# Every SBUF buffer on a multiple of 64 bytes, and one front step of an interleaved attention stage put before its neighbour

## The chip, the cores and the metric

The kernel runs on one core of one Trainium2 chip. The metric is the device time of one execution in microseconds. Three executions of the kernel before took 1845.09, 1844.79 and 1844.08 us, median 1844.79.

## The reference

Input `x` is [8, 256, 256] (8 rows of 256 tokens, 256 channels), `ctx` has the same shape. Three blocks follow one another, each with a residual and a layer norm, all in fp32:

```
x = layernorm(x + attn(x))          # 16 heads, three branches with one gate
x = layernorm(x + xattn(x, ctx))    # 16 heads of 16, full softmax over 256
x = layernorm(x + ffn(x))           # 8 experts, every one computed for every token

# attn: q = rms(x W_cq) W_dq; keys: latent (causal), 64 selected tokens, window (causal)
#       rope on 64 of 96 dims; out = (g0 a1 + g1 a2 + g2 a3) W_proj
# ffn:  route = softmax(top-2 of x Wr, the other scores zero)
#       h = relu(x W1[e] + b1[e]);  y = sum_e route[e] * (h W2[e] + b2[e])
```

The selected tokens are the 64 with the largest `x W_imp`. The hidden width of an expert is 1024.

## The kernel before

**Two stages.** `attention_stage` handles the 8 rows one after the other: attention, then cross attention. `expert_stage` then handles the 2048 tokens of all rows for 8 experts. Engines are programmed separately, and every dependence is a semaphore that a line of the kernel names; there is no planner. The order on each engine is written out by hand.

**The attention stage.** The work of one row has three parts. `front(i)` makes queries, keys and values of row i from `xin`: 21 steps, numbered from 0, one per `yield`. `heads(i)` runs scores, softmax, transposes and values of the 16 heads. `cross(i, following)` runs projection, layer norm and the cross attention of row i, and near its end starts the first heads of row i+1. `interleave(main, side)` (L147) zips the generator of row i's heads and cross attention (main) with `front(i+1)` (side): after every main step, one front step, except after the main steps whose numbers stand in `BREATHERS` (L42). Each engine has its own generators, and the same `BREATHERS` goes for all that are interleaved: TensorE, VectorE, ScalarE, GpSimd. SP (the loads) is not interleaved; its waits are on semaphores of other steps. In row 7, which no row follows, the side is `expert_front`, which turns the first rows for the experts and makes the first router scores.

**Where the number 13 or 14 lands.** On TensorE a row's main part yields 4 times in `heads` and 4 times before the loop `for h in range(NH + 4)` of `cross`; on the three other engines it yields 5 and 4 times. So main step 14 is h = 6 of that loop on TensorE, and h = 5 on the others. What a step h holds:

- TensorE: for even h the scores of heads h and h+1 (`scores_x`), the turning of head h-3 (`turn_probs_x`), every fourth time the values.
- VectorE: for even h the scores with mask and maximum of head h (`scores_x`), the reciprocal of head h-1 (`denominators`), then head h+1's scores; some copies.
- ScalarE: the copy of head h-3's turned probabilities (for the heads that VectorE does not copy), the exponentials of head h.
- GpSimd: the normalising of head h-1 (`normalise_x`).

Front step 11 holds: on TensorE `queries(1, 1)` and `queries(1, 2)` (L1457); on ScalarE `nope(2)` and `absorbed(0)`, which free the banks of these two products; on VectorE `key_turn(1, 3)`, the sum of `cmp1` and `cmp2` (L1131), their row sum `rank` (L1133) and `sel` (L1135); on GpSimd `rope_sums(2)` (L601, L607).

**The expert stage.** fp32 operands are split into a high and a low part of fp32r, and each product is three matmuls: hi x hi, hi x lo, lo x hi (all through L2171). Experts go in four turns of two; expert e = 0 of a turn uses `w_hi0`, `w_lo0`, expert e = 1 uses `w_hi1`, `w_lo1`. Each expert has 4 steps of 512 tokens. `hidden(s)` (L2224) makes 8 blocks `ps_H`: 48 matmuls with the weights stationary and 512 columns of `x_hi` or `x_lo` moving. `outputs(s)` (L2247) makes 4 blocks `ps_Y`: 96 matmuls with `h_hi` or `h_lo` stationary and 256 columns of the weights moving. The order is hidden(0), hidden(1), outputs(0), hidden(2), outputs(1), ..., outputs(6), outputs(7). In all there are 1536 `ps_H` matmuls and 3072 `ps_Y` matmuls. ScalarE takes `ps_H` out, VectorE makes `h_hi`, GpSimd `h_lo`; VectorE also adds the outputs and the two split the next expert's weights.

**Where the buffers lie.** An SBUF buffer starts at the next multiple of 32 bytes in each partition. The arena (`Shared`, L210) starts at byte 1152, 18 x 64, and every offset in it is a multiple of 64: `x_hi`, `x_lo`, `w_hi0`, `w_lo0`, `w_raw`, `rot`, `qT`, `kT` and others. Behind it come `ident`, `r_raw`, `r_hi`, `r_lo` and `b_r`; `b_r` is 32 bytes long, and what follows starts 32 past a multiple of 64, until another short buffer turns that round. In the attention stage the buffers `xin`, `cin`, `xT`, `cT`, `pa`, `qx`, `kx`, `vx` lie on a multiple of 64, and among those that do not are `w_proj`, `wx_q`, `wx_k`, `wx_v`, `wx_o`, `latT`, `sm`, `pr`, `pT_sb`, `oT`, `x1`. The expert stage reuses that space: `w_hi1` starts at 122720, `w_lo1` at 139104, `h_sb` at 155488, `h_hi` at 163680, `h_lo` at 196448. All five are 32 past a multiple of 64.

Of the kernel before, what the change touches and what calls it, by code (L numbers as in the profile page):

```python
# [7 lines left out]
F32 = mybir.dt.float32  # L8
# [7 lines left out]
P = 128  # L16
# [22 lines left out]
LOW = -3.0e38  # L39
MASK_FILL = -1.0e8  # L40

BREATHERS = (5, 9, 13)  # L42
HEAD_START = 2
VECTOR_TURNS = (1, 5, 9, 13, 14, 15)
ATT_SCALE = 1.0 / float(np.sqrt(np.float32(QK)))
# [26 lines left out]
class Signal:  # L72


    def __init__(self, sem, per, base=0):
        self.sem, self.per, self.base = sem, per, base
# [70 lines left out]
def interleave(main, side):  # L147
# [5 lines left out]
    for n, _ in enumerate(main):  # L153
        if n not in BREATHERS:
            next(side, None)
# [51 lines left out]
EARLY = 3  # L207


class Shared:  # L210


    def __init__(self, nc, ctx):
        base = -(-nc.sbuf_base // 32) * 32
        ctx.enter_context(nc.sbuf_tensor("arena", [P, 30208], F32))

        def put(name, at, shape, dt=F32):

            return nc.alloc_sbuf_tensor_at(name, shape, dt, offset=base + at)


        self.w_qd = put("w_qd", 0, [P, 4, HW])
        self.w_kw = put("w_kw", 8192, [P, NC, 3, HW])
        self.w_ks = put("w_ks", 20480, [P, NC, 3, HW])
        self.w_vw = put("w_vw", 32768, [P, NC, HW])
        self.w_vs = put("w_vs", 36864, [P, NC, HW])
        self.x_hi = put("x_hi", 0, [P, NC, NTOK], F32R)
        self.x_lo = put("x_lo", 16384, [P, NC, NTOK], F32R)
        self.big = put("big", 32768, [P, 2, TILES * NE * NE])


        self.rot = put("rot", 40960, [P, 2, NH, P])
        self.qT = put("qT_sb", 57344, [P, NH, T])
        self.kT = put("kT_sb", 73728, [QK, NH, KEEP + T])
        self.v1 = put("v1_sb", 94208, [P, NT, HW])
        self.vw = put("vw_sb", 98304, [P, NT, HW])
        self.vs = put("vs_sb", 102400, [KEEP, HW])
        self.w_raw = put("w_raw", 40960, [P, 4, 1024])
        self.w_hi0 = put("w_hi0", 57344, [P, 4, 1024], F32R)
        self.w_lo0 = put("w_lo0", 73728, [P, 4, 1024], F32R)  # L240
        self.small = put("small", 90112, [P, 6, TILES * NE])
        self.turned = put("turned", 94208, [NE, NTOK])
        self.b2 = put("b2_sb", 32768, [P, NE, C])
        self.b1 = put("b1_sb", 102400, [P, NE, NHT])
        self.rt = put("route_t", 102656, [P, NE, TILES])
        self.lower8 = put("lower8", 103168, [P, NE, NE])
        self.st = put("st2", 103424, [P, TILES, 6])
        self.mv = put("mv2", 103808, [P, TILES, 2])
        self.ve = put("ve2", 103936, [P, TILES])
        self.rstd = put("rstd2", 104000, [P, TILES])  # L250
        self.half = put("half2", 104064, [P, TILES])


        self.x2 = put("x2", 104448, [P, TILES, C])

        def sb(name, shape, dt=F32):
            return ctx.enter_context(nc.sbuf_tensor(name, shape, dt))

        self.ident = sb("ident", [P, P])
        self.r_raw = sb("r_raw", [P, NC, NE])  # L260
        self.r_hi = sb("r_hi", [P, NC, NE], F32R)
        self.r_lo = sb("r_lo", [P, NC, NE], F32R)
        self.b_r = sb("b_r", [P, NE])
# [9 lines left out]
def attention_stage(nc, outer, block, sh, w):  # L273

    ctx = ExitStack()
    with ctx:
        def sb(name, shape, dt=F32):
            return ctx.enter_context(nc.sbuf_tensor(name, shape, dt))

        def sem(name):  # L280
            return outer.enter_context(nc.semaphore(name))
# [21 lines left out]


        w_first = sb("w_first", [P, NC, PA])
        w_imp = sb("w_imp", [P, NC, 1])
        w_qd, w_kw, w_vw, w_ks, w_vs = sh.w_qd, sh.w_kw, sh.w_vw, sh.w_ks, sh.w_vs
        w_q = w_qd[0:QL, :, :]
        w_dv = w_qd[:, 0, :]
        w_proj = sb("w_proj", [P, 4, C])  # L310
        wx_q = sb("wx_q", [P, NC, C])
        wx_k = sb("wx_k", [P, NC, C])
# [1528 lines left out]
def expert_stage(nc, outer, block, sh, ends, w, out):  # L1841

    ctx = outer
    if True:
        def sb(name, shape, dt=F32):
            return ctx.enter_context(nc.sbuf_tensor(name, shape, dt))

        def sem(name):
            return ctx.enter_context(nc.semaphore(name))
# [21 lines left out]
        x2, x_hi, x_lo, w_raw, ident = sh.x2, sh.x_hi, sh.x_lo, sh.w_raw, sh.ident  # L1871
        small, scT, b1, b2 = sh.small, sh.turned, sh.b1, sh.b2
        w_hi = (sh.w_hi0, sb("w_hi1", [P, 4, 1024], F32R))
        w_lo = (sh.w_lo0, sb("w_lo1", [P, 4, 1024], F32R))
        h_sb = sb("h_sb", [P, 4, CH])
        h_hi = sb("h_hi", [P, 2, NHT, CH], F32R)
        h_lo = sb("h_lo", [P, 2, NHT, CH], F32R)
# [452 lines left out]
```

## Time and profile before

| what | value |
|---|---|
| median of three runs | 1844.79 us |
| the profiled execution | 1846.41 us |
| its span | 1844.3 us |
| mean granted TensorE clock | 0.988 |
| busy: VectorE, ScalarE, GpSimd | 1271.9, 886.3, 1043.4 us |
| attention stage, until the first expert matmul | 1116.17 us |

The profiled execution took 1.6 us more than the median of the runs; 2.1 us of it lie around the span. A busy time is the time in which an engine had an instruction in work; matmuls overlap one another, so the busy time of a group of matmuls is longer than the time that the group adds to the span. The spacing of matmuls is read from their starts. In the timeline a row gives the start, the time in work, engine, line, operation, output and inputs (for a matmul the moving operand stands first, then the stationary one), partitions and shape, how many were merged, and in brackets the idle time of the engine before it with what ended it.

### The profile page before, as it was taken

How to read it: one execution, taken by the hardware profiler on the slowest of the kernel's cores; microseconds unless marked ns; L12 is line 12 of the kernel's file. 1: busy time of each engine (PE TensorE's matmuls, PEld its weight loads, DVE VectorE, ACT ScalarE, POOL GpSimd, SP SyncE). 2: the span in 40 equal slices, each digit the busy share in tenths (PEclk: the TensorE clock that was granted, in tenths of full speed). 3: DMA queues.
4: the chain of work that ended last, by engine and by line, in shares of the span. 5: the costliest groups of instructions: out<-in, count | busy, mean ns of one | idle time of the engine just before them, and what ended most of it. 6: DMA issues, size and time to landing. Idle time of an engine off the chain costs nothing. (4 is left out here: it accounts for less than half of the span.)

```text
span 1844.3 us, 34047 instructions
## 1 busy us (share of the span) xinstructions
PE 1742.1 (94%) x11512; PEld 1350.0 (73%) x11512; DVE 1271.9 (69%) x4103; ACT 886.3 (48%) x2835; POOL 1043.4 (57%) x1451
## 2 busy tenths in 40 slices
PE   7899999999999999999999989999999999999998
PEld 4565665665765765756656647999999989998998
DVE  4668868868868867777788657755655565557556
ACT  1665856846846936937847763222222132213221
POOL 2454654745745735735636547656665576648553
PEclk9999999999999999999999979999999999999999
DMA  5000000000000000000000101100110001010001
GB/s 171 7 1 7 7 8 7 2 7 7 2 8 7 2 7 7 2 7 7 2 7 1 48 1 46 41 30 1 46 47 1 24 23 46 1 47 1 1 1 46
DMA packets 24669, 33.91 MB, mean 18 GB/s; under 512 B 5104, under 2 KB 20976, under 8 KB 24368
## 3 DMA queue, kind: packets, MB, share of 16 engines
q1 hardware_dynamic: 24496, 31.73, 5.3%
q8 instruction: 93, 1.52, 0.3%
q14 instruction: 80, 0.66, 0.1%
HBM read 29.62 MB, written 2.10 MB: 17 GB/s over the span
## 5 line engine op out<-in xcount | busy, mean ns | idle before, releaser
L1957 POOL TENSOR_TENSOR h_lo<-h_sb,h_hi 128x512 fp32r<-128x512 f32 x256 | 361.9, 1440 | 111.5 <-DVE h_hi L2132 111.5
L2003 ACT ACTIVATE h_sb<-ps_H,b_sb 128x512 f32<-128x512 f32 x256 | 176.2, 688 | 513.2 <-PE ps_H L2171 491.9
L621 POOL TENSOR_TENSOR pr<-pr,rden 128x128 f32<-128x128 f32 (+2 forms) x768 | 307.8, 435 | 120.0 <-DVE rden L1186 120.0
L830 ACT ACTIVATE pr<-sm,nmx 128x128 f32<-128x128 f32 (+2 forms) x768 | 311.5, 410 | 36.7 <-DVE nmx L1205 36.5
L2132 DVE CAST h_hi<-h_sb 128x512 fp32r<-128x512 f32 x256 | 232.0, 923 | 139.2 <-ACT h_sb L2003 138.5
L2171 PE MATMUL ps_Y<-w_hi,h_lo 128*128 128x256 f32 x1024 | 288.0, 281 | 0.0
L2171 PE MATMUL ps_Y<-w_hi,h_hi 128*128 128x256 f32 x1024 | 288.0, 281 | 0.0
L2171 PE MATMUL ps_Y<-w_lo,h_hi 128*128 128x256 f32 x1024 | 287.8, 281 | 0.0
L656 POOL TENSOR_TENSOR pr<-pr,rden 128x256 f32<-128x256 f32 x256 | 157.0, 634 | 190.6 <-DVE rden L1186 189.6
L1197 DVE CUSTOM_DVE_ANT_0 sm<-ps_S,cmask 128x128 f32<-128x128 f32 (+2 forms) x768 | 191.5, 308 | 35.2 <-PE ps_S L1392 19.7
L2171 PE MATMUL ps_H<-x_hi,w_hi 128*128 128x512 f32 x512 | 201.0, 393 | 1.9 <-POOL w_lo L663 1.9
L2171 PE MATMUL ps_H<-x_lo,w_hi 128*128 128x512 f32 x512 | 200.9, 392 | 0.0
L2171 PE MATMUL ps_H<-x_hi,w_lo 128*128 128x512 f32 x512 | 200.8, 392 | 0.0
L2171 PEld LDWEIGHTS ps_Y<-w_lo,h_hi 128*128 128x128 f32 x1024 | 194.5, 190 | 1.3
L2171 PEld LDWEIGHTS ps_Y<-w_hi,h_hi 128*128 128x128 f32 x1024 | 194.5, 190 | 1.2
L2171 PEld LDWEIGHTS ps_Y<-w_hi,h_lo 128*128 128x128 f32 x1024 | 194.5, 190 | 0.0
L883 ACT ACTIVATE pr<-sm,nmx 128x256 f32<-128x256 f32 x256 | 128.1, 502 | 90.3 <-DVE nmx L1312 89.8
L1616 PE MATMUL ps_T<-ident,pr 128*128 128x128 f32 (+1 forms) x1024 | 135.3, 275 | 21.8 <-POOL pr L621 7.3
L1616 PEld LDWEIGHTS ps_T<-ident,pr 128*128 128x128 f32 (+1 forms) x1024 | 109.7, 133 | 53.5 <-issue 36.7
L2114 DVE SCALAR_TENSOR_TENSOR x<-ps_Y,route_t,x 128x256 f32<-128x256 f32 x128 | 59.7, 480 | 126.0 <-PE ps_Y L2171 125.3
L830 ACT ACTIVATION_READ_ACCUMULATOR pr<-sm,nmx 128x1 f32 x768 | 146.5, 191 | 0.0
L1966 POOL TENSOR_TENSOR w_lo<-w_raw,w_hi 128x1024 fp32r<-128x1024 f32 x28 | 68.5, 2447 | 136.2 <-DVE w_hi L2121 136.2
(245 smaller groups left out, 3390.9 us busy)
## 6 DMA issues: line engine op xcount, KB each, us to landing
w_raw<-in_W SPq DMA_DIRECT2D x16, 1024.0 KB, 6.2
xin<-in_x SPq DMA_DIRECT2D x8, 256.0 KB, 3.1
cin<-in_ctx SPq DMA_DIRECT2D x8, 256.0 KB, 2.7
w_kw<-in_wink SPq DMA_DIRECT2D x2, 768.0 KB, 6.8
w_ks<-in_selk SPq DMA_DIRECT2D x2, 768.0 KB, 9.8
out<-x SPq DMA_DIRECT2D x3, 512.0 KB, 3.4
b_sb<-in_b SPq DMA_DIRECT2D x1, 1024.0 KB, 4.6
w_qd<-in_dq SPq DMA_DIRECT2D x1, 576.0 KB, 4.9
```

Source lines behind the costliest of these rows:

```text
L621: last = pool.tensor_tensor(p_, p_, rden[:, h % 2, n:n + 1].to_broadcast([P, width]), ALU.mult)
L656: last = pool.tensor_tensor(p_, p_, rden[:, h % 2, q:q + 1].to_broadcast([P, T]), ALU.mult)
L830: last = act.activation(pr[:, h % PR_SLOTS, a:a + width], sm[:, h % 2, a:a + width], ACT.Exp, bias=nmx[:, h % 2, n:n + 1], scale=ATT_SCALE ...
L883: last = act.activation(prx[:, h % PR_SLOTS, T * q:T * q + T], smx[:, h % 2, T * q:T * q + T], ACT.Exp, bias=nmx[:, h % 2, q:q + 1], scale ...
L1197: ins = dve.tensor_tensor_reduce(out=sm[:, h % 2, a:a + width], in0=ps(f)[:, off:off + width], in1=cmask[:, m:m + width], scale=1.0, scala ...
L1616: last = pe.transpose(ps(f)[0:width, dst:dst + P], p[:, a:a + width], ident[:, :])
L1957: pool.tensor_tensor(h_lo[:, s % 2, ht, :], h_sb[:, ht % 4, :], h_hi[:, s % 2, ht, :].bitcast(F32), ALU.subtract).then_inc(lo_sb.sem, 1)
L1966: pool.tensor_tensor(w_lo[nxt][:, s % 4, :], w_raw[:, s % 4, :], w_hi[nxt][:, s % 4, :].bitcast(F32), ALU.subtract).then_inc(w_split.sem, 1)
L2003: ins = act.activation(h_sb[:, ht % 4, :], pst[plan.bank(f)][:, :], ACT.Relu, bias=b1[:, 2 * i + s // NCH, ht:ht + 1])
L2114: dve.scalar_tensor_tensor(x2[:, tile, :], pst[plan.bank(f)][:, 0:C], rt[:, 2 * i + s // NCH, tile:tile + 1], x2[:, tile, :], ALU.mult, AL ...
L2132: dve.tensor_copy(h_hi[:, s % 2, ht, :], h_sb[:, ht % 4, :]).then_inc(hi_sb.sem, 1)
L2171: return pe.matmul(out_, lhsT, rhs, start=start, stop=stop)
```

## The change

A helper `placed` allocates a buffer; where the next multiple of 32 is not one of 64, it allocates a gap of 32 bytes ahead. All three `sb` helpers (Shared, attention stage, expert stage) go through it. The arena starts on a multiple of 64 already and stays. No instruction is added or removed by it. `BREATHERS` goes from (5, 9, 13) to (5, 9, 14): front step 11, which came after main step 14, comes after main step 13; all other front steps stay where they are.

```diff
-BREATHERS = (5, 9, 13)
+BREATHERS = (5, 9, 14)
...
+LINE = 64
+
+
+def placed(nc, ctx, name, shape, dt=F32):
+
+    gap = -(-(-nc.sbuf_base // 32) * 32) % LINE
+    if gap:
+        ctx.enter_context(nc.sbuf_tensor(f"{name}_gap", [P, gap // 4], F32))
+    return ctx.enter_context(nc.sbuf_tensor(name, shape, dt))
...
         def sb(name, shape, dt=F32):
-            return ctx.enter_context(nc.sbuf_tensor(name, shape, dt))
+            return placed(nc, ctx, name, shape, dt)
```

The last hunk stands three times, in `Shared`, `attention_stage` and `expert_stage`.

## Rows read from the trace of the kernel before

**Rows 1.** The page: busy time of the engines; the chain that ended last, by line.

```profile
PE 1742.1 (94%) x11512; PEld 1350.0 (73%) x11512; DVE 1271.9 (69%) x4103; ACT 886.3 (48%) x2835; POOL 1043.4 (57%) x1451
...
PE ps_Y L2171 19%; PE ps_H L2171 19%; PE ps_S L1392 2%; ACT pr L830 1%; PE ps_O L1392 1%; POOL w_lo L663 0%; PE ps_T L1616 0%; DVE sm L1197 0%; ACT pr L883 0%; DVE sm L1306 0%; PE ps_S L1728 0%; POOL pr L656 0%; PE ps_T L1728 0%; PE ps_X L1392 0%; DVE x L2093 0%
```

**Rows 2.** Stretches: length, engines' busy time, granted clock, DMA share, GB/s.

```profile
258.66:390.34 131.68, 123.19 (x854) 84.10 (x850) 102.48 (x435) 87.13 (x320) 74.19 (x143) 1.00 0.02 6
1060.00:1070.00 10.00, 6.69 (x37) 4.33 (x34) 6.13 (x21) 5.08 (x14) 2.45 (x3) 0.88 0.00 0
1070.00:1080.00 10.00, 8.74 (x35) 6.13 (x36) 6.26 (x28) 6.11 (x20) 4.73 (x8) 0.50 0.00 0
1080.00:1090.00 10.00, 10.00 (x56) 4.80 (x55) 3.84 (x23) 5.22 (x16) 3.16 (x6) 0.76 0.01 2
1299.00:1478.00 179.00, 179.00 (x1152) 162.63 (x1151) 106.52 (x136) 44.06 (x64) 109.77 (x72) 1.00 0.07 24
```

**Rows 3.** Timeline of TensorE, even expert: hidden(0), outputs(0), hidden(2) begin.

```profile
1299.21 0.39 PE L2171 MATMUL ps_H<-x_hi,w_hi 128*128 128x512 f32 x1
...
1320.98 0.28 PE L2171 MATMUL ps_Y<-w_hi,h_hi 128*128 128x256 f32 x1
...
1332.18 0.40 PE L2171 MATMUL ps_H<-x_hi,w_hi 128*128 128x512 f32 x1
```

**Rows 4.** Timeline of TensorE, odd expert: hidden(6), outputs(5), hidden(7) begin.

```profile
1421.63 0.40 PE L2171 MATMUL ps_H<-x_hi,w_hi 128*128 128x512 f32 x1
...
1432.84 0.28 PE L2171 MATMUL ps_Y<-w_hi,h_hi 128*128 128x256 f32 x1
...
1444.35 0.40 PE L2171 MATMUL ps_H<-x_hi,w_hi 128*128 128x512 f32 x1
```

**Rows 5.** Groups by line: count, busy us, mean ns of one, idle before, releaser.

```profile
L1217 DVE COPY pT_sb<-ps_T 128x512 f32<-128x512 f32 x64 | 42.7, 667 | 15.7 <-PE ps_T L1616 15.7
L1217 DVE COPY rot<-ps_T 128x512 f32<-128x512 f32 x64 | 42.1, 658 | 0.2 <-issue 0.2
...
L1392 PE MATMUL ps_O<-cT_sb,wx_q 128*128 128x256 f32 x64 | 15.2, 381 | 0.7 <-ACT cT_sb L712 0.7
...
L1392 PE MATMUL ps_S<-wx_v,cT_sb 128*128 128x256 f32 x64 | 15.1, 379 | 0.0
```

**Rows 6.** Timeline of TensorE, row 1, around the moved step.

```profile
296.43 0.60 PE L1728 MATMUL ps_S<-ident,pr 128*128 128x128 f32 x4
297.75 1.13 PE L1392 MATMUL ps_S<-kx_sb,qx_sb 32*128 32x256 f32 x8 [0.72 <-issue]
298.81 0.66 PE L1728 MATMUL ps_T<-ident,pr 128*128 128x128 f32 x4
299.30 1.88 PE L1392 MATMUL ps_S<-w_qd,latT_sb 96*128 96x512 f32 x4
301.54 0.63 PE L1728 MATMUL ps_S<-ident,pr 128*128 128x128 f32 x4 [0.35 <-DVE mx L1306]
...
304.54 0.70 PE L1392 MATMUL ps_S<-w_qd,latT_sb 96*128 96x512 f32 x1 [0.35 <-DVE pr L1007]
```

**Rows 7.** Timeline of VectorE, same stretch.

```profile
297.21 0.15 DVE L1186 RECIPROCAL rden<-den 128x2 f32<-128x2 f32 x1
...
299.74 0.97 DVE L1135 TENSOR_SCALAR sel<-rank 128x2 f32<-128x2 f32 x1
300.63 0.41 DVE L1306 CUSTOM_DVE_ANT_0 sm<-ps_S,sm 128x256 f32<-128x256 f32 x1
```

**Rows 8.** Timeline of GpSimd, same stretch.

```profile
295.49 1.18 POOL L656 TENSOR_TENSOR pr<-pr,rden 128x256 f32<-128x256 f32 x2 [2.97 <-DVE rden L1186]
297.44 2.03 POOL L656 TENSOR_TENSOR pr<-pr,rden 128x256 f32<-128x256 f32 x2 [0.77 <-DVE rden L1186]
299.43 1.26 POOL L601 TENSOR_TENSOR rot<-pr 128x512 f32<-128x512 f32 x1
```

**Rows 9.** Line L1135 (`sel`) alone: duration min/median/max, first and last start.

```profile
L1135 DVE TENSOR_SCALAR sel<-rank x8: 403/970/976, 48.0 to 961.4; 128x2 f32<-128x2 f32 x8
```

**Rows 10.** Waits of TensorE from 126.98 to 1049 us: total, times, longest.

```profile
PE ps_T L1616 <- DVE pT_sb L1217: 6.1, 8, 1.7
```

More of the change, by code:

```diff
@@ L277, in sb @@
         def sb(name, shape, dt=F32):
-            return ctx.enter_context(nc.sbuf_tensor(name, shape, dt))
+            return placed(nc, ctx, name, shape, dt)
         def sem(name):
@@ L1845, in sb @@
         def sb(name, shape, dt=F32):
-            return ctx.enter_context(nc.sbuf_tensor(name, shape, dt))
+            return placed(nc, ctx, name, shape, dt)
         def sem(name):
```

## The prediction

> **What bounds the kernel now.** I read the page's head and its chain first [rows 1]: TensorE is busy for 94% of the span, and two groups of one line, the hidden products (`ps_H`) and the output products (`ps_Y`) of the experts, hold 19% of the span each in the chain that ended last; no other line holds more than 2%. The table of stretches says the same by stage [rows 2]. A row of the attention stage lasts 131.68 us with TensorE busy for 123.19 of it, so it waits now and then. In a turn of two experts it is busy for all of the 179.00 us at granted clock 1.00 (the 2.4 GHz level), while VectorE has 106.52 and GpSimd 109.77. In the expert stage nothing but the spacing of the matmuls counts, and that is where the addresses can matter.
>
> **Part 1, addresses, TensorE in the expert stage.** The busy times of the groups overlap, so I take starts from the timeline. An even expert's weights lie in the arena (multiples of 64 before and after), an odd expert's in `w_hi1`, `w_lo1` (32 past one, before). `x_hi`, `x_lo` are in the arena; `h_hi`, `h_lo` lie 32 past one. So the trace holds both kinds of address side by side:
> - `ps_H`, even expert: moving and stationary operand on a multiple of 64. 96 matmuls from 1299.21 to 1320.98: 21.77/96 = 226.8 ns each [rows 3].
> - `ps_H`, odd: moving on, stationary off. 48 from 1421.63 to 1432.84: 233.5 ns [rows 4].
> - `ps_Y`, even: moving on, stationary (`h`) off. 96 from 1320.98 to 1332.18: 116.7 ns [rows 3].
> - `ps_Y`, odd: both off. 96 from 1432.84 to 1444.35: 119.9 ns [rows 4].
>
> At one column per cycle of 2.4 GHz, 512 columns take 213.3 ns and 256 take 106.7. What is over it: 13.5 (512, both on), 20.2 (512, stationary off), 10.0 (256, stationary off), 13.2 (256, both off). The second and third have the same kind of operands, and the excess halves with the columns, 20.2 to 10.0. So it goes with the columns, and the case that no row shows, 256 columns with both on, should have 13.5/2 = 6.7: 113.4 ns. Its bounds are 106.7 (no excess) and 116.7 (an aligned `h` gives nothing); I take 113.4, being the scaled row.
>
> After the change all four operands are on a multiple of 64. Of 1536 `ps_H` matmuls half are of odd experts: 768 x 6.7 = 5.1 us. Of 3072 `ps_Y`, 1536 even x (116.7 - 113.4) = 5.1, and 1536 odd x (119.9 - 113.4) = 10.0. Sum 20.2 us, all on the path, since TensorE has no idle time there. What is late next is not reached: TensorE's turn shrinks from 179 to about 174 us, GpSimd and VectorE need under 110 [rows 2]. Bounds of this term: `ps_Y` unchanged for an aligned `h` leaves 5.1 + 1536 x 3.2 = 10.0 us; no excess at all in `ps_Y` gives 5.1 + 15.4 + 20.3 = 40.8.
>
> The Trainium skill ("TensorE: Matmul & The Clock Gate", "Step-by-step: what each phase is for") says that the array reads stationary and moving operands through two separate ports, so that loading the next weights takes nothing from the running matmul. Rows 3 and 4 disagree: with the moving operand the same, 233.5 against 226.8 as the stationary one changes. By its "Back-to-back issue gap" a warm matmul takes N/2.4 plus 2.5 ns, an estimate of 109.2 ns for 256 columns; the sum by it is rival 2.
>
> **Addresses, everything else.** The attention stage's matmuls are plain fp32: the moving operand off (`wx_v`) takes 379 ns, the stationary one off (`wx_q`) 381, at 256 columns [rows 5]; the 2 ns, 64 times each, is 0.1 us. VectorE's copy from PSUM into the aligned `rot` takes 658 ns, into `pT_sb`, off, 667 [rows 5]; 64 x 9 ns = 0.6 us of an engine that is not the bound. I count both at nothing, between 0 and -1 us. The gaps add no instruction, semaphore or DMA, and the loads keep their sizes.
>
> **Part 2, the moved step.** One front step (number 11) goes before the main step that it followed, in seven rows. It has two `queries` products on TensorE, two copies on ScalarE, on VectorE a key copy and the three operations that end in `sel`, on GpSimd the two sums of `rope_sums(2)`. It issues no DMA, and nothing is moved on SP: its waits are on later steps. What it is moved past differs by engine, since TensorE's generator runs one step ahead: on TensorE the scores of heads 6 and 7 and the turning of head 3, on VectorE only head 4's reciprocal, on GpSimd head 4's normalising, on ScalarE head 5's exponentials. Row 1, by the rows:
> - TensorE idles 0.72 us before the scores of heads 6 and 7 (297.75), and 0.35 before turning head 4 (301.54) [rows 6]. After, the queries (1.88 us) fill the first gap, the scores start near 298.8, and turning head 3 ends near 300.4.
> - VectorE has no gap from 297.21 on [rows 7]: reciprocal, key copy, two operations on `cmp`, then `sel`, which takes 0.97 us beside GpSimd's rope sums (from 299.43) [rows 8]. In row 0, where it runs alone, it takes 403 ns [rows 9]. After, the sums run from 296.67 to 299.2, GpSimd is quiet when `sel` comes, and `sel` saves 0.57 us: the reciprocal comes near 300.0 instead of 297.21, the scores of head 6 near 300.1 instead of 300.63.
> - GpSimd then waits for that reciprocal: head 4's normalising starts near 300.2 and takes between 1.18 and 2.03 us [rows 8], so TensorE turns head 4 between 301.4 and 302.2, against 301.54.
> - The next queries wait for VectorE (0.35, at 304.54) [rows 6], which is up to 0.5 earlier.
>
> So a row wins up to 0.5 us or loses up to 0.66; I take -0.3, nearer the gain, because the end of the stretch hangs on VectorE: 7 x 0.3 = 2.1 us, bounds -3.5 and +4.6. In row 7 the step is the first router product; TensorE idles there repeatedly, so I count it at nothing, give or take 1 us.
>
> **The sum.** 20.2 + 2.1 = 22.3 us off the profiled execution's 1846.41 (span 1844.3) is 1824.1. The profiled one is 1.6 us above the median of three, so against 1844.79 it is 1822.5.
>
> **Rivals.**
> 1. *The address parity is not the cause.* Odd weights and `h` also lie higher in each partition than the arena; rows 3 and 4 cannot separate place from offset. For it: no other operation shows an effect [rows 5]. Against it: the excess ordered by how many operands are off, 13.5, 20.2 at 512 columns. Then only part 2 is left: 1842.7. 12%. The Trainium skill ("SBUF — State Buffer", "Specifications (TRN2)") gives lines of 16 bytes, of which 32 is a multiple; by that rule 32 past a multiple of 64 would cost nothing either, and rows 3 and 4 would need another reason.
> 2. *Aligned output products lose nearly all excess*, down to 109.2 instead of 113.4 ns: 3072 x 4.2 = 12.9 us more, 1809.6. Against it: even `ps_H`, aligned throughout, keeps 13.5 ns. 7%.
> 3. *Only the moving operand matters in `ps_Y`:* 10.0 + 2.1 gives 1832.7. Against it: the stationary one alone made `ps_H` slower. 10%.
> 4. *The moved step costs:* normalising head 4 takes 2.03, all seven rows lose 0.66: 4.6 instead of -2.1, 1829.2. 8%.
> 5. *Slower: the clock falls in the rows.* After waits of the kind that the moved step lengthens (TensorE may now stand from 300.4 to 302.2), the granted clock drops, as in row 7: 0.88, 0.50, 0.76 in three stretches of 10 us [rows 2], 8.6 us of full clock lost. It turns the sum over if it happens in three rows of seven (25.8 against 22.3): 1848; in all, 1882. Against it: the rows already hold waits up to 1.7 us [rows 10], at clock 1.00 [rows 2]. 3%.
>
> **How the numbers follow.** My forecast has the remaining 60%, its own range 1818 to 1827 (part 2's bounds, and `ps_Y` within 1 ns). Predicted 1822.5. The range runs from rival 2 (1809) over rivals 3 and 4 to 1837, where part 2 at its worst meets rival 3; outside are rivals 1 and 5, 15%. Under 0.2%, 3.7 us, a measurement of this kernel cannot tell a difference from none. Faster: 60 + 7 + 10 + 8, and a little of rival 1, is 0.86; the same 0.10 (rival 1); slower 0.04 (rival 5, and rival 1 with part 2 at its worst).
>
> **What would show it.** In the timeline after: `ps_H` of an odd expert at 226.8 ns like an even one, `ps_Y` at 113.4 in both, a turn of 174 us instead of 179. 116.7 in both would be rival 3, 233.5 and 119.9 unchanged rival 1. In a row: no idle time before the scores of heads 6 and 7, `sel` near 0.4 us, a wait for GpSimd or VectorE before turning head 4, and a row of 131.4 us instead of 131.7. A granted clock under 1.00 in rows 1 to 6 would be rival 5. Wrong altogether if the stretch before the experts grows by more than 5 us.

## The result, and the profile after

The changed kernel takes 1837.75 us in the median (1834.69 to 1841.49, 6 runs), the kernel before beside it 1845.59 (6 runs): ratio 0.9955 with a 95% interval of 0.9938 to 0.9971. That is 7.8 us less, where 22.3 were forecast; the time lies just above the forecast range (1809 to 1837). The profiled execution is the longest of the six, 1841.49 us, with a span of 1839.3. Line numbers are 11 higher than before.

The page: TensorE is as busy as before [rows 1].

```profile
PE 1743.4 (95%) x11512; PEld 1355.7 (74%) x11512; DVE 1268.5 (69%) x4103; ACT 886.5 (48%) x2835; POOL 1041.6 (57%) x1451
```

Stretches after (columns as in [rows 2]): one row of the attention stage, and a turn of two experts.

```profile
253.48:384.56 131.08, 123.33 (x850) 84.02 (x851) 101.06 (x436) 87.11 (x321) 73.85 (x143) 1.00 0.02 6
...
1294.34:1473.34 179.00, 179.00 (x1152) 163.88 (x1151) 109.05 (x136) 44.18 (x64) 109.91 (x72) 1.00 0.07 24
```

The row lasts 131.08 us instead of 131.68, with VectorE busy for 101.06 instead of 102.49. The turn was to shrink to 174 us and still fills 179 with matmuls. TensorE's timeline shows why; these rows answer to [rows 3] (even expert) and [rows 4] (odd expert).

```profile
1294.34 0.40 PE L2182 MATMUL ps_H<-x_hi,w_hi 128*128 128x512 f32 x1
...
1316.13 0.28 PE L2182 MATMUL ps_Y<-w_hi,h_hi 128*128 128x256 f32 x1
...
1327.64 0.40 PE L2182 MATMUL ps_H<-x_hi,w_hi 128*128 128x512 f32 x1
```

```profile
1417.32 0.40 PE L2182 MATMUL ps_H<-x_hi,w_hi 128*128 128x512 f32 x1
...
1428.23 0.28 PE L2182 MATMUL ps_Y<-w_hi,h_hi 128*128 128x256 f32 x1
...
1439.74 0.40 PE L2182 MATMUL ps_H<-x_hi,w_hi 128*128 128x512 f32 x1
```

Differences of starts over the counts (96, 96; 48, 96), beside those before:

| | forecast | before | after |
|---|---|---|---|
| `ps_H` even | 226.8 | 226.8 | 21.79/96 = 227.0 |
| `ps_H` odd | 226.8 | 233.5 | 10.91/48 = 227.3 |
| `ps_Y` even | 113.4 | 116.7 | 11.51/96 = 119.9 |
| `ps_Y` odd | 113.4 | 119.9 | 11.51/96 = 119.9 |

The hidden products of the odd experts do what was forecast (768 x 6.2 = 4.8 us won). The output products of the even experts became slower by about as much: three of an expert's four steps by 3.2 ns (1152 x 3.2 = 3.7 us lost), the fourth by 2.1 (384 x 2.1 = 0.8 us). That fourth step, outputs(3), stands behind the first hidden products of the odd expert, and took 11.31/96 = 117.8 ns before already, with the same operands as the other three. In the kernel before:

```profile
1387.61 0.28 PE L2171 MATMUL ps_Y<-w_hi,h_hi 128*128 128x256 f32 x1
...
1398.92 0.39 PE L2171 MATMUL ps_H<-x_hi,w_hi 128*128 128x512 f32 x1
```

The output products of the odd experts did not move. From the first matmul of this turn to that of the next it is 179.38 us before and 179.34 after.

What is won at an equal clock, is won in the rows. The timelines of TensorE, VectorE and GpSimd around the moved step, for the row of [rows 6 to 8]; this row begins 2.4 us later after (253.48) than before (251.09).

```profile
298.82 0.60 PE L1739 MATMUL ps_S<-ident,pr 128*128 128x128 f32 x4
299.38 1.98 PE L1403 MATMUL ps_S<-w_qd,latT_sb 96*128 96x512 f32 x4
301.29 1.13 PE L1403 MATMUL ps_S<-kx_sb,qx_sb 32*128 32x256 f32 x8
...
303.52 0.63 PE L1739 MATMUL ps_S<-ident,pr 128*128 128x128 f32 x4 [0.51 <-DVE mx L1317]
...
306.30 2.32 PE L1403 MATMUL ps_S<-w_qd,latT_sb 96*128 96x512 f32 x4
```

```profile
300.20 0.67 DVE L1142 TENSOR_TENSOR cmp<-cmp 128x512 f32<-128x512 f32 x1
...
301.63 0.40 DVE L1146 TENSOR_SCALAR sel<-rank 128x2 f32<-128x2 f32 x1
301.94 0.15 DVE L1197 RECIPROCAL rden<-den 128x2 f32<-128x2 f32 x1
```

```profile
299.03 1.28 POOL L612 TENSOR_TENSOR rot<-pr 128x512 f32<-128x512 f32 x1
300.26 1.75 POOL L618 TENSOR_TENSOR rot<-pr,rt 128x512 f32<-128x512 f32 x1
302.18 1.18 POOL L667 TENSOR_TENSOR pr<-pr,rden 128x256 f32<-128x256 f32 x2 [0.17 <-DVE rden L1197]
```

The gap before the scores (0.72 us) is filled and `sel` is at 0.40, as forecast. New to the forecast is the sum on `cmp`: 0.67 us, where it took 1.12. With it the reciprocal is ready 0.45 us earlier than the forecast put it (301.94 - 2.4 = 299.5, forecast 300.0), normalising head 4 takes 1.18, not up to 2.03, and head 4 is turned at 303.52 - 2.4 = 301.1, against 301.54 before. The next queries (306.30) wait no more: 0.63 us are won by there.

By stretches between the first matmuls of a row (`ps_X<-ident,xin`), before to after: 131.69 to 130.95, 131.68 to 131.08, 132.06 to 131.31, so 0.6 to 0.75 a row. In the other three rows the granted clock differs: two of them hold one 10 us stretch at 0.83 before (from 724.83 and 854.83) and last 133.1 and 133.2, one does after (0.87 from 595.87, 132.28). From the start of row 7 to the first expert matmul it is 203.39 before and 199.73 after, from there to the end 728.15 and 729.55, and from the first row's start to the second's 103.44 and 106.70; in each of these three the granted clock is under 1.00 for a part, and that part differs from kernel to kernel. Two executions with the same mean granted clock, 0.988, are 4.9 us apart (1846.41 before, 1841.49 after), as seven rows of 0.7 us would have it. The other 2.9 us of the 7.8 go along with the clock: the other five executions of the changed kernel have a mean of 0.989 to 0.992.

### The profile page after: what moved, and what is told of

Same layout as the page of the kernel before. It is cut to its first block and busy times, and to the rows that moved or that the text cites. A ratio compares the mean times of both kernels' runs of the same rounds, so it can differ in the third digit from the quotient of the medians.

```text
span 1839.3 us, 34047 instructions
## 1 busy us (share of the span) xinstructions
PE 1743.4 (95%) x11512; PEld 1355.7 (74%) x11512; DVE 1268.5 (69%) x4103; ACT 886.5 (48%) x2835; POOL 1041.6 (57%) x1451
## 5 line engine op out<-in xcount | busy, mean ns | idle before, releaser
L2143 DVE CAST h_hi<-h_sb 128x512 fp32r<-128x512 f32 x256 | 238.1, 945 | 133.6 <-ACT h_sb L2014 133.4
L667 POOL TENSOR_TENSOR pr<-pr,rden 128x256 f32<-128x256 f32 x256 | 151.1, 612 | 185.1 <-DVE rden L1197 185.1
```

Of the source, the lines that this page charges most:

```text
L667: last = pool.tensor_tensor(p_, p_, rden[:, h % 2, q:q + 1].to_broadcast([P, T]), ALU.mult)
L2143: dve.tensor_copy(h_hi[:, s % 2, ht, :], h_sb[:, ht % 4, :]).then_inc(hi_sb.sem, 1)
```

## Experiments

Two theories were put up once the result was in. Theory A, for part 1: what counts is not whether an address is a multiple of 64, but how the two operands stand to each other. Rival: the place in memory, or chance. Theory B, for part 2: VectorE and GpSimd take turns, and the moved step ends two collisions. Rival: TensorE's filled gap. Spacings are worked out as above, from the first matmul of a block to the first of the next; for the tables, "d" is the start of the stationary operand less that of the moving one, modulo 256 bytes.

### e1_addr_only and e2_step_only: the two parts alone

```diff
 e1: the changed kernel with
-BREATHERS = (5, 9, 14)
+BREATHERS = (5, 9, 13)
 e2: the kernel before with
-BREATHERS = (5, 9, 13)
+BREATHERS = (5, 9, 14)
```

> The changed kernel with the third cross step without front work put back to number 13, so the addresses alone are changed. Reading of the two traces (theory 'same offset'): what counts for an fp32r matmul is whether moving and stationary operand begin at the same offset from a multiple of 64. At 512 columns the same offset is the fast case (226.8 ns against 233.5), at 256 columns it is the slow one (119.9 against 116.7). Then 768 odd hidden products win 6.7 ns (5.1 us) and 1536 even output products lose 3.2 ns (4.9 us): no difference from before, 1845 us, row period 131.7 us as before. Rival 'own offset of each operand': the two terms are the same here, also 1845. Rival 'the 8 us came from the addresses' (through other engines in the attention stage): about 1838, row period 131.0.

> The kernel before with only the third cross step without front work moved from 13 to 14; no address changes. If the moved step made the gain: the row period falls from 131.68 to 131.0 us, 7 x 0.7 = 4.9 us, and the whole is 1840 us or a little under; the spacings of the expert stage stay at 226.8 and 233.5 (hidden) and 116.7 and 119.9 (outputs). If the addresses made it: 1845 us and a row period of 131.7.

e1 took 1845.34 us, ratio 0.9993 (0.9983 to 1.0003): the addresses alone make no difference that can be told from none. e2 took 1837.30, ratio 0.9949 (0.9935 to 0.9963): the step alone gives as much as the whole change (0.9955). The same row in e1 and in e2 (stretches, columns as in [rows 2]):

```profile
251.15:382.86 131.71, 123.18 (x851) 84.06 (x851) 102.52 (x436) 87.15 (x321) 74.19 (x143) 1.00 0.02 6
```

```profile
250.89:381.95 131.06, 123.31 (x850) 84.03 (x851) 101.07 (x436) 87.08 (x321) 73.81 (x143) 1.00 0.02 6
```

### e6_pe_act, e7_dve_pool, e8_row7_only: which engine's order it is

```diff
 the kernel before with
-def interleave(main, side):
+def interleave(main, side, breathers=BREATHERS):
...
 and (5, 9, 14) given to it in
+e6: TensorE and ScalarE, all rows
+e7: VectorE and GpSimd, all rows
+e8: TensorE, ScalarE and VectorE, row 7 alone (expert_front)
```

> The kernel before, with the third free cross step one later on TensorE and ScalarE only; VectorE and GpSimd keep the old order. Theory 'taking turns' (the row is won on VectorE: the sum on cmp falls from 1.12 to 0.67 us and sel from 0.97 to 0.40, because neither meets a GpSimd operation in the middle any more): the row stays at 131.7 us (131.5 to 131.9), cmp stays 1.12 and sel 0.97, though TensorE's 0.72 us gap before the scores of heads 6 and 7 is gone. Rival 'the filled gap' (the row is won on TensorE): 131.0 us a row.

> The other half: the kernel before, with the step one later on VectorE and GpSimd only; TensorE and ScalarE keep the old order. Theory 'taking turns': cmp 0.67, sel 0.40 and most of the gain, a row of 131.0 us (130.9 to 131.3). Rival 'the filled gap': 131.7 us, with VectorE's shorter operations followed by a longer wait for TensorE. If neither half alone wins, both are needed.

> The kernel before, with the step one later only in row 7 (the first router product, on TensorE, ScalarE and VectorE). Theory 'row 7 by itself': rows 0 to 6 as before (131.7, two of them 133.1), the stretch from row 7's start to the first expert matmul 200 to 201 us instead of 203.4, and the first turn of two experts 184.6 instead of 183.0; in all about 1.4 us less. Rival 'the clock' (in the stretch around the router products the granted clock falls to 0.5 and 0.8, and what is lost there depends on when the row arrives, not on the step): 203.4 within 0.7, no difference in time.

e6: 1842.66 us, ratio 0.9984 (0.9974 to 0.9994). e7: 1836.86, ratio 0.9952 (0.9937 to 0.9968). e8: 1844.43, ratio 0.9988 (0.9975 to 1.0001). One row (columns as in [rows 2]) and the two operations (columns as in [rows 9]) of e6, then the same of e7:

```profile
248.92:380.61 131.69, 123.33 (x851) 84.05 (x851) 102.53 (x436) 87.11 (x321) 74.19 (x143) 1.00 0.02 6
```

```profile
L1132 DVE TENSOR_TENSOR cmp<-cmp x8: 848/1118/1120, 45.2 to 957.2; 128x512 f32<-128x512 f32 x8
L1136 DVE TENSOR_SCALAR sel<-rank x8: 406/968/969, 46.8 to 959.0; 128x2 f32<-128x2 f32 x8
```

```profile
248.03:378.79 130.76, 122.94 (x850) 84.09 (x851) 101.66 (x436) 87.14 (x321) 73.84 (x143) 1.00 0.02 6
```

```profile
L1132 DVE TENSOR_TENSOR cmp<-cmp x8: 673/674/848, 45.5 to 948.9; 128x512 f32<-128x512 f32 x8
L1136 DVE TENSOR_SCALAR sel<-rank x8: 403/406/413, 47.1 to 950.3; 128x2 f32<-128x2 f32 x8
```

Theory B holds for the rows and its rival falls: with the new order on TensorE and ScalarE alone the row stays at 131.69, with it on VectorE and GpSimd alone it is 130.76, even better than with all four. All the same e6 is faster than the kernel before by some 3 us, clear of noise. Its rows are as before, so this lies elsewhere: its stretch from row 7 on is 200.70 us instead of 203.39, with a granted clock of 0.95 instead of 0.93.

In the kernel before, `cmp` began while GpSimd had been normalising from 297.44 [rows 8]:

```profile
297.87 1.12 DVE L1131 TENSOR_TENSOR cmp<-cmp 128x512 f32<-128x512 f32 x1
```

`sel` began at 299.74 during the first rope sum (299.43) and ended with it, at 300.7 [rows 7, 8]. In the changed kernel `cmp` starts first (300.20), and the second rope sum (300.26) is the one that gets longer, 1.75 us instead of 1.27, where nothing hangs on it. The Trainium skill ("SBUF — State Buffer", "Who interferes with whom") says that VectorE and GpSimd share one pair of ports to SBUF, that an operation of VectorE with two inputs there needs it against a GpSimd operation that reads there, and that the later one waits until the other has finished. The trace agrees in part: `cmp` takes 1.12 us as the later one and 0.67 as the first, and the rope sum behind it is held up. But the first of the two normalising operations, which began 0.43 us ahead of `cmp`, took 1.00 us too, where two of them take 1.18 elsewhere [rows 8], and so it was in all seven rows of the kernel before. Here the first one did not keep its time, and the measurement decides: both got longer.

e8 is undecided. Its rows are as before (131.70), its stretch from row 7 on fell from 203.39 to 200.34 as that of e2 did, but its whole time can't be told from no difference.

### e3_h_off and e5_xw_off: other offsets in the expert stage

```diff
 e3: the changed kernel with (e5: the arena and w_hi1, w_lo1 shifted so, h not)
+        as_it_comes("h_shift", [P, 8])
-        h_hi = sb("h_hi", [P, 2, NHT, CH], F32R)
-        h_lo = sb("h_lo", [P, 2, NHT, CH], F32R)
+        h_hi = as_it_comes("h_hi", [P, 2, NHT, CH], F32R)
+        h_lo = as_it_comes("h_lo", [P, 2, NHT, CH], F32R)
```

> The changed kernel, but the two buffers h_hi and h_lo begin 32 past a multiple of 64 as they did before; all weights stay on a multiple of 64. 'Same offset': the output products have different offsets in both experts and go from 119.9 to 116.7 ns, 3072 x 3.2 = 9.8 us less than the changed kernel, the hidden products stay at 226.8: about 1828 us. 'Own offset' (an aligned stationary operand is dear at 256 columns): the same 1828. 'Place in the partition, not offset': h lies where it did up to 32 bytes, so 119.9 stays, 1838 us.

> The changed kernel with other addresses in the expert stage: the arena (x_hi, x_lo, and the even experts' weights) and w_hi1, w_lo1 all 32 past a multiple of 64, h_hi and h_lo on one. Theory 'same offset' (what counts is whether moving and stationary operand have the same offset from a multiple of 64; same is the fast case at 512 columns and the slow one at 256): ps_H 227 ns and ps_Y 116.7 ns in every expert, against 227 and 119.9 in the changed kernel: 3072 x 3.2 = 9.8 us less, about 1828; and 3072 x 1.6 = 4.9 us less than the kernel with h alone off. Rival 'a multiple of 64 is what counts': everything but h is now off, so ps_H 233 in every expert and ps_Y no better than 116.7: 1536 x 6.5 = 10 us given back, no gain over the changed kernel. Second rival, 'offset 0 and 32 differ by place': ps_Y 118.3 as in the run with h off, then about 1833.

e3: 1832.99 us, ratio 0.9925 (0.9911 to 0.9938); `ps_Y` 118.3 ns in both experts. e5: 1832.83, ratio 0.9930 (0.9916 to 0.9944); again 118.3, and `ps_H` 227 to 228 though x and weights are both off a multiple of 64. So a multiple of 64 is not what counts; two operands that are off together are as good for `ps_H` as two that are on. But the 116.7 ns expected of both came in neither: "same or not" is too coarse.

### e4_table and e9_offsets: the matmuls by themselves

Both hold only blocks of 96 fp32r matmuls between arrays at multiples of 128, read at an offset; the reference is not computed. In e4 the letters of a block give the moving and the stationary offset, z = 0, q = 16, h = 32, t = 48.

> No part of the reference is computed: blocks of 96 fp32r matmuls of 512, 256 and 128 columns, each block with one pair of offsets from a multiple of 64 for moving and stationary operand (0, 16, 32 and 48 bytes; a tile is named by width and by the letters z, q, h, t for moving, then stationary). No other engine works meanwhile, and all pairs lie at one place of the partition. 'Same offset': 512 columns 226.8 ns for zz and hh, 233.5 for zh and hz; 256 columns 119.9 for zz and hh, 116.7 for zh and hz. 'Own offset': hz at 256 columns is 119.9 or more, as its stationary operand is aligned, and hh at 512 is as slow as zh or slower. 'Place': all pairs of one width are alike. The offsets 16 and 48 have no row so far: near the slow case if a line is 32 bytes or more, like the others if it is 16.

TensorE's timeline of e4, first matmuls of blocks of 256 columns:

```profile
245.39 0.29 PE L65 MATMUL half_zz<-mov_hi,stat_hi 128*128 128x256 f32 x1
...
256.91 0.28 PE L65 MATMUL half_zh<-mov_hi,stat_hi 128*128 128x256 f32 x1
...
268.26 0.28 PE L65 MATMUL half_hz<-mov_hi,stat_hi 128*128 128x256 f32 x1
...
279.46 0.28 PE L65 MATMUL half_hh<-mov_hi,stat_hi 128*128 128x256 f32 x1
...
290.97 0.28 PE L65 MATMUL half_zq<-mov_hi,stat_hi 128*128 128x256 f32 x1
```

zz 11.52/96 = 120.0, zh 118.2, hz 116.7, hh 119.9. At 512 columns it is the other way round: zz 226.8, hh 227.0, zh and hz 233.3. At 128 columns all four lie between 111.1 and 111.7. So the first rival of the prediction, place, falls: the same arrays give both spacings. And of these four pairs, one offset for both operands is the best case at 512 columns and the worst at 256.

The offsets 16 and 48 do not fit theory A. qq has one offset for both operands and takes 118.4 ns at 256 columns and 230.0 at 512. qt has a difference of 32 and takes 119.9 (11.51/96) and 227.2, like pairs without one:

```profile
336.20 0.28 PE L65 MATMUL half_qt<-mov_hi,stat_hi 128*128 128x256 f32 x1
...
347.71 0.22 PE L65 MATMUL short_zz<-mov_hi,stat_hi 128*128 128x128 f32 x1
```

So what follows is shown only for starts at multiples of 32, as all buffers of these kernels have; the others stay open.

> Only matmuls, as in the first table (the reference is not computed): blocks of 96 between arrays that all begin at a multiple of 128, read at offsets in steps of 32 bytes, named by the letters of the moving and the stationary offset (a = 0, b = 32, c = 64, d = 96, e = 128 and so on). Theory 'difference, modulo 128': what counts is stationary minus moving offset, modulo 128. At 256 columns 0 costs 119.9 ns (aa, cc, dd, ae, ea), 32 costs 118.3 (ab, af, cd, and ha, da, where the moving one is ahead), 96 costs 116.7 (ad, ah, ba, fa, dc); 64 (ac, ag, ca, bd, db) is open, 115 to 118. At 512 columns 0 costs 227 (aa, ae, cc) and 32 or 96 cost 233. Rival 'same offset, modulo 64': ac and ca as aa, 119.9 and 227, and ad as ab.

TensorE's timeline of e9 (a = 0, b = 32, c = 64, ...):

```profile
45.72 0.28 PE L64 MATMUL half_aa<-mov_hi,stat_hi 128*128 128x256 f32 x1
...
57.23 0.28 PE L64 MATMUL half_ab<-mov_hi,stat_hi 128*128 128x256 f32 x1
...
68.59 0.28 PE L64 MATMUL half_ac<-mov_hi,stat_hi 128*128 128x256 f32 x1
...
79.90 0.28 PE L64 MATMUL half_ad<-mov_hi,stat_hi 128*128 128x256 f32 x1
...
148.03 0.28 PE L64 MATMUL half_ca<-mov_hi,stat_hi 128*128 128x256 f32 x1
...
158.91 0.28 PE L64 MATMUL half_da<-mov_hi,stat_hi 128*128 128x256 f32 x1
```

ab is 11.36/96 = 118.3 ns, ac 117.8 and ca 10.88/96 = 113.3, the forecast value. All blocks of 256 columns, sorted by d:

| d | spacing in ns (blocks) |
|---|---|
| 0 | 119.9 (aa, cc, dd) |
| 32 | 118.3 (ab, cd, ha) |
| 64 | 117.8 (ac), 113.5 (bd), 113.7 (ga) |
| 96 | 117.4 (ad), 117.3 (fa) |
| 128 | 120.0 (ae), 118.7 (ea) |
| 160 | 120.0 (af), 119.9 (da) |
| 192 | 117.8 (ag), 113.4 (ca, db) |
| 224 | 116.7 (ba, dc), 117.9 (ah) |

Modulo 256, not 128 as expected: ad (96) and ba (224) differ, and da (160) is not as ab (32). At 512 columns d = 0 gave 227, ca 229.0 and all else 232 to 234. The kernels fit in: before, d was 224 in the even experts' `ps_Y` (116.7) and 0 in the odd ones' (119.9); the change made it 0 in all. It was 32 in e3 and e5 (118.3). At 64, 128, 192 and 224 the table has two values.

### e10_h_96, e11_best and e15_224: using d

```diff
 e10: as e3, but
-        as_it_comes("h_shift", [P, 8])
+        as_it_comes("h_shift", [P, 24])
 e11: e10, with TensorE's and ScalarE's rows 0 to 6 in the order before (5, 9, 13)
 e15: e11, with h_hi and h_lo allocated ahead of w_hi1 and w_lo1
```

> The changed kernel with h_hi and h_lo 96 past a multiple of 128; x and all weights stay on one. Theory 'difference, modulo 128': ps_Y 116.7 ns in every expert (118.3 with h 32 past, 119.9 in the changed kernel), ps_H 227; 3072 x 1.6 = 4.9 us less than with h 32 past, about 1828. Rival 'same offset, modulo 64': no difference from h 32 past, about 1833.

> The kernel of the run before with, in rows 0 to 6, the old order on TensorE and ScalarE and the new one on VectorE and GpSimd (in row 7 all new): rows of 130.77 us instead of 130.95, 1.3 us less, about 1827. If the two parts disturb each other (the clock in row 7 and the first expert turn depends on when they begin): up to 2 us more than the run before.

> The order of e11, with h_hi and h_lo allocated ahead of w_hi1 and w_lo1, so that stationary minus moving is 224 modulo 256 in the output products of every expert and 0 in the hidden products, at other places than in any kernel so far. Theory 'difference, modulo 256': ps_Y 116.7 ns as in the even experts of the kernel before and in then_ba of the history table, ps_H 227: 3072 x 0.6 = 1.8 us less than e11, about 1824. Rival 'place': some other spacing between 117.3 and 119.9, no gain or up to 8 us more.

e10 (d = 96): 1829.00 us, ratio 0.9917 (0.9900 to 0.9935), `ps_Y` 117.3: the table's value for 96, not the 116.7 expected. e11: 1825.84, ratio 0.9894 (0.9877 to 0.9911), rows of 130.73. e15 (d = 224): 1824.21, ratio 0.9900 (0.9884 to 0.9917). Its intervals and those of e11 overlap; what tells is the output products' timeline, 11.20/96 = 116.7, with the arrays at places that no kernel had used:

```profile
1303.67 0.28 PE L2187 MATMUL ps_Y<-w_hi,h_hi 128*128 128x256 f32 x1
...
1314.87 0.40 PE L2187 MATMUL ps_H<-x_hi,w_hi 128*128 128x512 f32 x1
```

### e12_32_96, e13_history, e14_nudge, e16_odd_one: two spacings at one difference

```diff
 e12: e11 with the arena and w_hi1, w_lo1 32, h_hi, h_lo 96 past a multiple of 128 (d = 64)
 e16: e12 and, in outputs(s),
+        if tt == 0 and s < STEPS - 1 and (i, s) != (0, 0):
+            mm(pst[plan.bank(f)][:, 0:16], h_hi[:, s % 2, 0, tok], w_hi[e][:, 2, 0:16], True, True)
```

> The order of the run before (e11), with other addresses in the expert stage: x and all weights 32 past a multiple of 128, h_hi and h_lo 96 past one. Theory 'both offsets modulo 128' (the second table: moving 32, stationary 96 takes 113.5 ns at 256 columns, block bd; two operands at the same offset 227 ns at 512): ps_H 227, ps_Y 113.5 in every expert, against 117.3 in the run before: 3072 x 3.8 = 11.7 us less, about 1814. Rival 'the table does not carry over' (in the kernel the order of the operands differs): ps_Y between 116.7 and 119.9, then 1824 to 1834.

e12 took 1828.54 us, ratio 0.9907 (0.9890 to 0.9924), and is a miss. Its first step of output products, and a later one:

```profile
1132.05 0.38 PE L2188 MATMUL ps_Y<-w_hi,h_hi 128*128 128x256 f32 x1
...
1143.05 0.40 PE L2188 MATMUL ps_H<-x_hi,w_hi 128*128 128x512 f32 x1
...
1309.42 0.28 PE L2188 MATMUL ps_Y<-w_hi,h_hi 128*128 128x256 f32 x1
...
1320.73 0.40 PE L2188 MATMUL ps_H<-x_hi,w_hi 128*128 128x512 f32 x1
```

11.00 us for 96 in the first, 11.31 (117.8 ns) in the later one and in all others: one kernel with both of the table's values at d = 64. So the addresses leave something open, and TensorE's own past was the suspect. e13 (matmuls alone, the reference is not computed) puts the same pairs behind a pause and behind other matmuls; e14, also without the reference, puts a single odd matmul between.

> Only matmuls, as in the tables (the reference is not computed). Blocks of 96 at 256 columns, each either behind a pause of TensorE of a microsecond or two (names rest..) or directly behind 48 other matmuls (names then.. behind lead..): 512 columns with both operands at the moving offset, 256 columns so, or 256 columns with the two offsets exchanged. Theory 'history': at a difference of 64 or 192 there are two spacings, 113.5 and 117.8, and which one a block gets depends on what TensorE did just before: behind a pause 113.5 for bd, ac and ca alike, behind a stream of 512 columns 117.8, as in the run before from the second expert step on. Rival 'the pair of offsets': bd and ca 113.5 and ac 117.8 whatever stands ahead; then the 117.8 of the run before is due to the order of the kernel's operands. For control ae (128), ah (224, 116.7 or 117.9) and ba (224, 116.7): by 'history' ah and ba agree behind the same lead.

```profile
46.63 0.38 PE L85 MATMUL rest_bd<-mov_hi,stat_hi 128*128 128x256 f32 x1 [0.79 <-DVE spare L66]
...
57.62 0.40 PE L85 MATMUL lead_bb<-mov_hi,stat_hi 128*128 128x512 f32 x1
...
68.53 0.28 PE L85 MATMUL then_bd<-mov_hi,stat_hi 128*128 128x256 f32 x1
...
79.83 0.28 PE L85 MATMUL lead_bb<-mov_hi,stat_hi 128*128 128x256 f32 x1
```

The same 96 matmuls take 10.99 us behind a pause and 11.30 behind the stream of 512 columns. So do ac's; ca differs: 117.8 behind a pause (from the second matmul on) and behind the stream, 113.3 behind 256-column matmuls of one offset. The rival (the pair decides) falls, and so does the part of the theory that a pause brings the fast spacing to all. ah is 117.8 behind a pause, and ah and ba are both 116.7 behind the stream, so the odd value of ah in e9 was history too, like that of outputs(3) in the kernel before (d = 224). ae (128) takes 118.6 behind a pause and 120.0 behind the stream.

> Only matmuls (the reference is not computed). Each block of 96 at 256 columns with the differences 64 (bd) and 192 (ca) stands behind 48 matmuls of 512 columns with one offset, with a single odd matmul of 0, 16, 32, 64, 96, 128, 192 or 384 columns between (the number in the block's name). Theory 'history': what the stream before leaves is a phase, so some of the sizes turn the block from 117.8 to 113.5 ns, and not all; without the odd one both are at 117.8. Rival 'only idle time or a different kind of stream does it': 117.8 behind every size.

TensorE's timeline of e14: bd directly behind the stream, then with a matmul of 16 columns ahead.

```profile
57.36 0.28 PE L71 MATMUL then_bd<-mov_hi,stat_hi 128*128 128x256 f32 x1
...
68.66 0.40 PE L71 MATMUL lead<-mov_hi,stat_hi 128*128 128x512 f32 x1
...
79.57 0.17 PE L65 MATMUL then_bd<-mov_hi,stat_hi 128*128 128x16 f32 x1
...
90.58 0.40 PE L71 MATMUL lead<-mov_hi,stat_hi 128*128 128x512 f32 x1
```

11.30 us without it, 11.01 with it, though it is one matmul more. Every size from 16 to 384 columns does this for bd; none does it for ca, which stays at 117.8.

> The kernel of e12 (x and weights 32 past, h 96 past a multiple of 128: difference 64) with one odd matmul of 16 columns ahead of the output products of an expert step, into the bank that the products then begin anew; not in the very first step, which was at 113 already, and not in the last of a turn, which follows other output products. Theory 'history': the odd one turns the output products from 117.8 to 113.5 ns as block then16_bd of e14; a step of them takes 11.01 us with it instead of 11.31, 31 x 0.30 = 9.3 us less than e12, about 1818 to 1819. Rival 'the table does not carry over': 117.8 stays and the odd one costs 0.1 us a step, 3 us more than e12, about 1831.

e16 took 1817.98 us, ratio 0.9855 (0.9831 to 0.9880): 10.6 us less than e12 and the fastest version here, by the medians 19.8 us under the changed kernel. Its output products, the odd one first:

```profile
1304.82 0.39 PE L2188 MATMUL ps_Y<-w_hi,h_hi 128*128 128x16 f32 x2
...
1315.82 0.40 PE L2188 MATMUL ps_H<-x_hi,w_hi 128*128 128x512 f32 x1
```

11.00 us instead of 11.31 with one matmul more. There are 27 odd matmuls; the last step of each of the four turns follows another step of output products and keeps their spacing. So 31 of 32 steps win: 31 x 0.31 = 9.6 us. History is shown, in the table and in the kernel. What exactly TensorE carries over from one matmul to the next, and why one odd matmul turns bd and not ca, was not tried and stays open.

## Why the prediction was wrong, point by point

- What bounds the kernel was read rightly: only the spacing of matmuls counts in the expert stage, where e3, e5, e10, e15 and e16 won theirs.
- **Odd `ps_H`**, 5.1 us: right in place and size (4.8).
- **"The excess goes with the columns", so 113.4 ns with both operands on a multiple of 64**: this is the step that failed. It was read off two rows, 20.2 ns at 512 columns and 10.0 at 256 [rows 3, 4], which are one case: d = 224 in both (122720 - 1152 and 163680 - 58496, modulo 256; 58496 is `w_hi0`). It was then carried over to d = 0, where the excess does not go with the columns: 13.5 ns at 512, the best case there, and 13.2 at 256, among the worst. The row for "256 columns, d = 0" was in hand: the odd `ps_Y` at 119.9 [rows 4], read as "both off" where it meant "no difference". So even `ps_Y` lost 4.5 us instead of winning 5.1, odd `ps_Y` won 0 instead of 10.0, and the sum of part 1 was 0 within the noise (e1) instead of 20.2, below the lower bound of 10.0 given for it.
- The lower bound of that term (116.7, "an aligned `h` gives nothing") excluded a loss; nothing in the rows did.
- **Rival 1**, place, gave nearly the right time for part 1 by the wrong cause: e4 has all arrays at one place and shows the effect. Rival 3 had `ps_Y` at 116.7 in both experts; both came to 119.9. Rival 2's 109.2 ns is shown by no run: no pair of addresses came under 113.3 at 256 columns (e9). The Trainium skill ("TensorE: Matmul & The Clock Gate", "Step-by-step: what each phase is for") has the two operands read through separate ports. In e4 and e9 the spacing goes from 113.3 to 120.0 ns with nothing changed but where the operands start and which matmuls stood before, so here the measurement decides.
- **Part 2** was right in its mechanism, and a term was left out. The filled gap, `sel` at 0.40 and the earlier reciprocal came as worked out; e6 and e7 show that VectorE's and GpSimd's order wins the row, as the choice "nearer the gain, because the end hangs on VectorE" had it. The `cmp` sum was counted at its old 1.12 us and took 0.67. With these 0.45 us the -0.3 a row becomes -0.7, as measured; seven rows are 4.9 us instead of 2.1. Rival 4, the moved step costs, fell with it.
- **Row 7** at nothing, give or take 1 us: its stretch fell by 3.7, of which 0.7 belongs to the seventh moved step of the rows, early in it. The rest goes with the clock there, 0.93 before and 0.96 after. e6 and e8 point to the step moved in row 7 (200.70 and 200.34 us with rows as before), but e8's whole time can't be told from no difference, so the cause stays open.
- **Rival 5**, a lower clock in the rows, went the other way: one 10 us stretch at 0.83 to 0.87 after, two before. The four traces with the old order on VectorE and GpSimd (before, e1, e6, e8) have two rows of 133 us each; the ten with the new order have one such slower row (132) or none. Why is not shown.
- **The upper end of the range**, 1837, is rival 3's 1832.7 plus 4.6, and so counts part 2's gain of 2.1 us beside its loss. Rival 3 with part 2 at its worst is 1844.79 - 10.0 + 4.6 = 1839.4. That the measured time lies below that is luck, as neither of the two happened.

## What to carry to other kernels

Where a stage is bound by back-to-back matmuls, compute the spacing from starts for each pair of operands and compare by the difference of their addresses, not by each address alone; rounding every buffer up to one alignment can make all differences alike, as it did here, and that can be the worst case. Before scaling an effect from one size to another, look for a row with the same condition at the other size. When a step is moved, list each operation of VectorE that it carries with what GpSimd runs beside it before and after: two operations lost 1.0 us a row to collisions in a stage whose profile named TensorE as busy for 94%.

## What the runs showed of the hardware that was not expected

- fp32r matmuls back to back at granted clock 1.00: 256 columns take 113.3 to 120.0 ns by the difference of the operands' addresses modulo 256, 512 columns 227 at difference 0 and up to 234 else, 128 columns 111.1 to 111.7 (e4, e9). This holds for addresses at multiples of 32; at offsets of 16 and 48 the same differences gave other spacings (qq, qt in e4).
- At differences 64 and 192 there are two stable spacings at 256 columns, 113.3 to 113.7 and 117.8 ns, at 224 there are 116.7 and 117.8, at 128 118.6 and 120.0. Which one a run of matmuls keeps is set by what TensorE did just before (e13), and at difference 64 one odd matmul of 16 columns switched it in all 27 steps that got one (e14, e16).
- When `cmp` on VectorE and an operation of GpSimd collide, the one that starts later gets longer: `cmp` 1.12 instead of 0.67 us in the kernel before, the rope sum 1.75 instead of 1.27 in the changed one. The one that starts first can get longer too: the normalising operation took 1.00 us, with `cmp` 0.43 us behind it, where two of them take 1.18 elsewhere.
